# A decoder block: the mixer's products ordered by distance, 36 columns for 40, and its sums made in halves

### What is the reference?

```python
kv = jnp.einsum('bhil,bhjl->bijhl', k_, v_)          # k_ = v_ = context: kv[i,j] == kv[j,i]
kv_f = jnp.fft.rfft(kv, n=fft_size)
kernel_f = jnp.fft.rfft(ssm_kernel, n=fft_size)
y = jnp.fft.irfft(kv_f * kernel_f, n=fft_size)[..., :L]   # causal convolution along l (512)
out = y + kv * D[None, None, None, :, None]
out = jnp.einsum('bijhl,bhil->bjhl', out, q_)        # q_ = layer norm of x
```

### What was edited?

The number of columns a group falls from 40 to 36: distances 0 to 3 keep 8 products each, distance 4 keeps 4. The products are laid out distance first, channel second. VectorE's three products become four. Its reduction becomes two additions of halves (8 rows to 4, 4 rows to 2), and GpSimd adds the last two rows, one head and a bit later, through a new two-buffer tile `pairs_of` and the semaphores `halved` and `paired`. GpSimd's and VectorE's loops have their first and last turns written out.

```diff
--- before.py
+++ after.py
@@ -30,8 +30,9 @@
 PAIRS = DIAGS * MD
 MW = MD + DIAGS - 1
 MIRROR = DIAGS - 2
-SPILL = MIRROR * MD
-TERMS = (MD + MIRROR) * MD
+SPOT = MD + MIRROR
+TERMS = MD * SPOT
+USED = PAIRS - MD // 2
 NX, F = 8, 352
 FC = (F + P - 1) // P
 FLAST = F - (FC - 1) * P
@@ -119,7 +120,8 @@
         KV = 4
         kv = at("kv", [P, KV, EC * B, PAIRS], 128)
         qe = at("qe", [P, 2, EC * B, MW], 64)
-        terms_at = at("terms", [P, SPILL + EC * B * TERMS], 148)
+        pairs_of = at("pairs_of", [P, 2, EC * B, 2, MD], 67)
+        terms_at = at("terms", [P, EC * B * TERMS], 148)
         kern_sb = at("kern_sb", [MH, KPAD], 180)
         skip_c = at("skip_c", [MH, 1], 201.5)
 
@@ -248,6 +250,7 @@
         strip_in = [sem(f"strip_in{r}") for r in range(NS)]
         kv_ready, qe_ready = sem("kv_ready"), sem("qe_ready")
         y_full, y_read, mixed = sem("y_full"), sem("y_read"), sem("mixed")
+        halved, paired = sem("halved"), sem("paired")
 
         x2T_full, x2_ready = sem("x2T_full"), sem("x2_ready")
         ln3 = {k: sem(f"ln3_{k}") for k in ("stats", "aggr", "var", "rstd", "out")}
@@ -521,10 +524,16 @@
                 if free:
                     pool.wait_ge(y_full, h - KV + 1)
                 c = cx[:, :, bass.ds(h, 1), :].squeeze(2)
-                pool.tensor_tensor(kv[:, r, :, :].rearrange("p n (i d) -> p n i d", d=DIAGS),
-                                   c[:, :, 0:MD].unsqueeze(3).to_broadcast([P, EC * B, MD, DIAGS]),
-                                   windows(c, [[MW * MH, EC * B], [1, MD], [1, DIAGS]]),
+                pool.tensor_tensor(kv[:, r, :, :].rearrange("p n (d i) -> p n d i", d=DIAGS),
+                                   c[:, :, 0:MD].unsqueeze(2).to_broadcast([P, EC * B, DIAGS, MD]),
+                                   windows(c, [[MW * MH, EC * B], [1, DIAGS], [1, MD]]),
                                    ALU.mult).then_inc(kv_ready, 1)
+
+            def outputs(h, r):
+
+                pool.wait_ge(paired, h + 1)
+                pool.tensor_tensor(mixer_rows(h), pairs_of[:, r % 2, :, 0, :], pairs_of[:, r % 2, :, 1, :],
+                                   ALU.add).then_inc(mixed, 1)
 
             def low_parts(e, m):
 
@@ -536,13 +545,22 @@
                 if h == KV - 1:
                     pool.wait_ge(qx_ready, TILES)
                 products(h, h, False)
-            with pool.Fori(1, MH // KV) as i:
+            for h in range(KV, 2 * KV):
+                products(h, h - KV, True)
+                if h > KV:
+                    outputs(h - KV - 1, (h - KV - 1) % 4)
+                if h % 2 == 0:
+                    low_parts(0, h % 4 // 2)
+            with pool.Fori(2, MH // KV) as i:
                 for r in range(KV):
                     products(KV * i + r, r, True)
+                    outputs(KV * (i - 1) + r - 1, (r - 1) % 4)
                     if r % 2 == 0:
                         low_parts(i - 1, r // 2)
-            for m in range(2):
-                low_parts(NX - 1, m)
+            for h in range(MH - KV - 1, MH):
+                outputs(h, h % 4)
+                if h - (MH - KV - 1) in (1, 3):
+                    low_parts(NX - 1, (h - (MH - KV - 1)) // 2)
 
 
             for t in range(TILES):
@@ -952,35 +970,50 @@
 
 
 
-            def contract(h, r):
-                y = convolved(r)[:, :, 0:PAIRS].rearrange("p n (i d) -> p n i d", d=DIAGS)
+            def contract(h, r, free):
+                y = convolved(r)
+                whole = y[:, :, 0:MD * (DIAGS - 1)].rearrange("p n (d i) -> p n d i", i=MD)
                 q = qe[:, r % 2, :, :]
                 z = terms_at[:, :]
 
-                def spots(start, dims):
-
-                    return windows(z, [[TERMS, EC * B]] + dims, SPILL + start)
+                def spots(row, at, shape):
+
+                    return windows(z, [[TERMS, EC * B]] + shape, row * SPOT + at)
 
                 dve.wait_ge(qe_ready, h + 1)
                 dve.wait_ge(y_full, h + 1)
 
-                dve.tensor_tensor(spots(0, [[MD, MD], [1, DIAGS]]), y,
-                                  windows(q, [[MW, EC * B], [1, MD], [1, DIAGS]]), ALU.mult)
-                dve.tensor_tensor(spots(MD + DIAGS, [[MD, MD], [MD + 1, MIRROR]]), y[:, :, :, 1:1 + MIRROR],
-                                  q[:, :, 0:MD].unsqueeze(3).to_broadcast([P, EC * B, MD, MIRROR]), ALU.mult)
-                dve.tensor_tensor(spots(DIAGS - 2 * MD, [[MD, MIRROR], [MD + 1, MIRROR]]),
-                                  y[:, :, MD - MIRROR:MD, 1:1 + MIRROR],
-                                  q[:, :, MD - MIRROR:MD].unsqueeze(3).to_broadcast([P, EC * B, MIRROR, MIRROR]),
+                dve.tensor_tensor(spots(0, 0, [[SPOT, DIAGS - 1], [1, MD]]), whole,
+                                  windows(q, [[MW, EC * B], [1, DIAGS - 1], [1, MD]]), ALU.mult)
+                far = MD // 2
+                dve.tensor_tensor(spots(DIAGS - 1, 0, [[far, 2], [1, far]]),
+                                  y[:, :, USED - far:USED].unsqueeze(2).to_broadcast([P, EC * B, 2, far]),
+                                  windows(q, [[MW, EC * B], [far, 2], [1, far]], far), ALU.mult)
+                dve.tensor_tensor(spots(DIAGS, 1, [[SPOT + 1, MIRROR], [1, MD]]), whole[:, :, 1:1 + MIRROR, :],
+                                  q[:, :, 0:MD].unsqueeze(2).to_broadcast([P, EC * B, MIRROR, MD]), ALU.mult)
+                dve.tensor_tensor(spots(DIAGS, 1 - MIRROR, [[SPOT + 1, MIRROR], [1, MIRROR]]),
+                                  whole[:, :, 1:1 + MIRROR, MD - MIRROR:MD],
+                                  q[:, :, MD - MIRROR:MD].unsqueeze(2).to_broadcast([P, EC * B, MIRROR, MIRROR]),
                                   ALU.mult).then_inc(y_read, 1)
                 dve.wait_ge(y_read, h + 1)
                 carry()
-                dve.tensor_reduce(mixer_rows(h), spots(0, [[MD, MD], [1, MD]]), AX.X, ALU.add).then_inc(mixed, 1)
-                dve.wait_ge(mixed, h + 1)
+                half = MD // 2
+                dve.tensor_tensor(spots(0, 0, [[SPOT, half], [1, MD]]), spots(0, 0, [[SPOT, half], [1, MD]]),
+                                  spots(half, 0, [[SPOT, half], [1, MD]]), ALU.add).then_inc(halved, 1)
+                dve.wait_ge(halved, h + 1)
+                if free:
+                    dve.wait_ge(mixed, h - 1)
+                half = MD // 4
+                dve.tensor_tensor(pairs_of[:, r % 2, :, :, :], spots(0, 0, [[SPOT, half], [1, MD]]),
+                                  spots(half, 0, [[SPOT, half], [1, MD]]), ALU.add).then_inc(paired, 1)
+                dve.wait_ge(paired, h + 1)
 
             dve.wait_ge(qx_ready, TILES)
-            with dve.Fori(0, MH // NS) as i:
+            for h in range(NS):
+                contract(h, h, h >= 2)
+            with dve.Fori(1, MH // NS) as i:
                 for r in range(NS):
-                    contract(NS * i + r, r)
+                    contract(NS * i + r, r, True)
 
 
             def normalise(t):
@@ -1337,9 +1370,9 @@
                     pe.wait_ge(y_read, h - 1)
                 for lo in range(EC):
                     for m in range(lo + 1):
-                        mm = pe.matmul(convolved(r)[:, B * lo:B * lo + B, 0:PAIRS],
+                        mm = pe.matmul(convolved(r)[:, B * lo:B * lo + B, 0:USED],
                                        strip[:, r, P * (lo - m):P * (lo - m) + P],
-                                       kv[:, r, B * m:B * m + B, :],
+                                       kv[:, r, B * m:B * m + B, 0:USED],
                                        start=(m == 0), stop=(m == lo))
                 mm.then_inc(y_full, 1)
```

### Where does the old version spend its time?

One profiled execution on the slowest core, in us unless ns is written; L12 is line 12 of the kernel. 1 busy time (PEld: TensorE's weight loads), 2 busy tenths in 40 slices (PEclk: granted clock), 3 DMA queues, 4 the chain that ended last, 5 costly groups with the idle time before them and its releaser, 6 DMA issues.

```text
span 1012.2 us, 16736 instructions
## 1 busy us (share of the span) xinstructions
PE 886.8 (88%) x5125; PEld 683.9 (68%) x5126; DVE 617.1 (61%) x1845; ACT 325.0 (32%) x912; POOL 306.3 (30%) x346
## 2 busy tenths in 40 slices
PE   3989998999999987699998895957999999999991
PEld 3877777777777865466655563647787878787870
DVE  6676877687785866399999999965222222222220
ACT  3463645454454554011111221310222222222220
POOL 4100100000100000466666652213345444544421
PEclk9998999899898986799999997975999999999996
DMA  9000000000000060255665652988266676534326
GB/s 343 7 2 1 2 1 3 0 0 0 0 2 1 2 250 1 99 201 200 243 216 212 212 202 118 321 304 337 52 165 183 162 218 173 118 72 74 62 41 186
DMA packets 34194, 121.14 MB, mean 120 GB/s; under 512 B 4256, under 2 KB 4256, under 8 KB 33440
## 3 DMA queue, kind: packets, MB, share of 16 engines
q1 hardware_dynamic: 25408, 100.07, 27.2%
q0 software_dynamic: 8736, 20.45, 10.5%
HBM read 78.75 MB, written 45.96 MB: 123 GB/s over the span
## 4 chain that ended last, share of the span: by engine, by line
PE 56%; DVE 30%; issue 8%; ACT 2%; POOL 1%; DMA 1%; DVEq 1%; POOLq 0%; ACTq 0%
PE ps L1178 15%; PE ps L1441 15%; PE ps L1461 10%; DVE QX L977 7%; DVE terms L967 5%; DVE terms L969 5%; PE ps L1235 4%; PE ps L1248 3%; PE ps L1434 2%; DVE terms L971 2%; DVE sc L855 2%; PE ps L1188 1%; PE ps L1452 1%; PE ps L1262 1%; ACT sc L658 1%
## 5 line engine op out<-in xcount | busy, mean ns | idle before, releaser
L1340 PE MATMUL ps<-kv,strip 128*128 128x320 f32 x640 | 180.8, 439 | 15.7 <-DVE terms L971 15.0
L1441 PE MATMUL ps<-whl,xgTh 128*128 x624 | 169.6, 354 | 3.2 <-DVE xgTl L1131 1.6
L1340 PEld LDWEIGHTS ps<-kv,strip 128*128 128x128 f32 x640 | 120.4, 192 | 76.1 <-issue 24.8
L1441 PEld LDWEIGHTS ps<-whl,xgTh 128*128 128x128 f32 x624 | 109.0, 191 | 21.6 <-issue 21.6
L658 ACT ACTIVATE sc<-sc,nm 128x128 f32<-128x128 f32 (+1 forms) x256 | 112.8, 445 | 22.5 <-DVE nm L843 22.2
L1461 PE MATMUL ps<-wd,guT 128*128 (+1 forms) x234 | 107.1, 593 | 0.8 <-DVE guT L1140 0.8
L1441 PE MATMUL ps<-whl,xgTl 128*128 x312 | 101.3, 325 | 0.0
L1138 DVE COPY guT<-ps 128x256 f32<-128x256 f32 x39 | 16.6, 425 | 135.7 <-PE ps L1452 135.7
L465 POOL TENSOR_TENSOR rs<-ve,mhalf 128x2 f32<-128x2 f32 x16 | 11.4, 712 | 267.1 <-DVE ve L806 267.1
L1235 PE MATMUL ps<-kT,qT 32*128 32x128 f32 (+1 forms) x512 | 70.6, 366 | 15.5 <-DVE mx L839 15.5
L524 POOL TENSOR_TENSOR kv<-cx 128x1280 f32 (+1 forms) x32 | 74.3, 2333 | 23.2 <-PE ps L1340 22.7
(11 more groups left out here) (172 smaller groups left out, 1657.4 us busy)
## 6 DMA issues: line engine op xcount, KB each, us to landing
whl<-split_weights SPq DMA_DIRECT2D x32, 704.0 KB, 5.8
split_weights<-xhi SPq DMA_DIRECT2D x16, 704.0 KB, 3.2
split_weights<-xlo SPq DMA_DIRECT2D x16, 704.0 KB, 5.2
strip<-kern_rows SPq DMA_DIRECT2D x32, 256.0 KB, 4.6
cx<-ctx_rev SPq DMA_DIRECT2D x1, 6144.0 KB, 18.1
wd<-w_down SPq DMA_DIRECT2D x8, 768.0 KB, 11.2
xraw<-w_up SPq DMA_DIRECT2D x8, 704.0 KB, 4.2
xraw<-w_gate SPq DMA_DIRECT2D x8, 704.0 KB, 4.1
```

Of the source, the lines that this page charges most:

```text
L1340: mm = pe.matmul(convolved(r)[:, B * lo:B * lo + B, 0:PAIRS], strip[:, r, P * (lo - m):P * (lo - m) + P], kv[:, r, B * m:B * m + B, :], st ...
L1441: mm = pe.matmul(ps[:, bank_w, 0:F], rows[:, r % 2, c, :], whl[:, bass.ds(e, 1), m, part, F * c:F * c + F].squeeze(1), start=(c == 0 and i ...
```

### How fast was the old version?

| | |
|---|---|
| median of 3 runs | 1013.92 us (1012.62 to 1014.06) |
| the profiled execution | 1013.98 us, span 1012.2 us |
| TensorE matmul busy | 886.8 us (88%) |
| VectorE busy | 617.1 us (61%) |
| GpSimd busy | 306.3 us (30%) |
| the mixer | about 430 to 627 us of the span |
| in it, 480 to 530 us, busy | PE 45.59, VectorE 47.13, ScalarE 10.00, GpSimd 30.95 us; granted clock 1.00 |
| GpSimd's `low_parts`, 16 times | 3183 ns each |

### What was expected?

VectorE was taken to bound the mixer: products and additions of 5.35 us, plus a 0.15 us wait less some overlap, about 5.4 us a head instead of 6.15. 23 us saved, less 1, gave 992 us, 8 times in 10 between 983 and 1004.

### What happened to the run time?

The edit cost 1.5% of the run time.

The changed kernel takes 1029.41 us (1028.23 to 1029.72, 4 runs) against 1013.99 for the kernel before (4 runs): the ratio is 1.0149 with a 95% interval of 1.0131 to 1.0167. It is 15.4 us slower. The forecast was 992 us.

The account below looks back on a forecast made before the run.

Parts of the forecast that it names:

- VectorE sets the pace in the mixer: Mixer: VectorE is busy for nearly all of a 6.15 us head; TensorE needs 5.62 us, then waits for it.
- The products, at 1.27 + 0.49 + 1.0 + 0.6: VectorE in the mixer: predicted times per head for products of 1,024, 256, 768 and 288 elements, in us.
- the line on which the other instructions were put: VectorE price: about 1.0 ns an element over 0.25 us, from a 2,048-element addition and a 1,280-element product.
- The additions, at 1.27 + 0.72 us: VectorE in the mixer: predicted times per head for the new additions of 1,024 and 512 elements.
- TensorE at 5.1 us a head: Mixer matmuls: 288 columns streamed for 320, 5.62 x 0.9 = 5.1 us, under VectorE's 5.4.
- GpSimd near 4.5 us a head: Mixer: GpSimd's products, low parts and 256 new additions (about 0.5 us) together stay near 4.5 us a head.
- Less than 1 us exposed by the last head's addition: Mixer's end: only the last head's GpSimd addition is exposed, under 1 us; what follows moves along unchanged.
- 32 heads times 0.72 us: Mixer saving: 32 heads x 0.72 us = 23 us, less 1, giving about 992 us.
- The way to the other side: Mixer: 768-element product stays 1.54 us, VectorE's additions run at half speed; head 7 us, kernel about 1,030; slower 0.06.

### Why was the prediction wrong?

The main cause of the 15.4 us: the two additions that replace VectorE's reduction read both operands from SBUF, and such an instruction and one of GpSimd take turns: whichever is issued second waits until the other's instruction has ended. Alone the additions take 1.22 and 0.69 us; in the changed kernel their means are 1.75 and 1.75 us. That is 1.59 us a head too much, 51 us in 32 heads, against the 36 us that the change would save without it ((6.17 - 5.05) x 32, 5.05 us being a head of the changed kernel in which nothing met). With GpSimd's products and low parts cut to 8 elements each the changed kernel takes 975.89 us; the same cut in the kernel before leaves it at 1016.29, beside 1015.0. And the kernel before, with its one-operand reduction made into a two-operand addition of the same size and the same time alone, rises from 1014.24 to 1035.71 us.

Step by step:

- That VectorE sets the pace in the mixer, at 6.15 us a head: right, before and after.
- The products, at 1.27 + 0.49 + 1.0 + 0.6 = 3.36 us: they took 1.23 + 0.41 + 0.95 + 0.45 = 3.04, so this term was 0.32 us too high. That the 768-element product would fall from 1.54 us to the line on which the other instructions were put, about 1.0 ns an element over 0.25 us, once its output lay in adjacent runs of eight was right (0.95 us); so did the 288-element one, from 0.67 to 0.45, whose runs are still of three elements but are written adjacent. This points to the 36 bytes between the elements written, and not to the shortness of the runs, as what had cost time; but q's operand is read in another order too, and neither was tried by itself.
- The additions, at 1.27 + 0.72 us: here the prediction failed. Their price came from an instruction with two SBUF operands in another stage (the split of the attention weights, 2,048 elements, 2286 ns), which ran four times and was never issued well into a GpSimd instruction. As a time alone it holds: 1.22 and 0.69 us are the least times. Beside GpSimd's products and low parts the same instructions took up to 3.36 and 3.54 us, 3.50 us a head together instead of 1.99. The trace of the kernel before has a sign of it, on GpSimd's side. Of its eight additions of 1,024 elements in the attention stage seven take 2.40 us, and the first, issued while VectorE's split was in flight, 4.28; it ends 2.22 us after that split. The DMA engines were also busier then, so by itself this is a hint and no proof:

```profile
13.60 2.28 DVE L888 TENSOR_TENSOR wlo<-wraw,whi 128x2048 fp32r<-128x2048 f32 x1
13.82 4.28 POOL L471 TENSOR_TENSOR X<-X,bo_b 128x1024 f32<-128x1024 f32 x1
...
71.69 2.40 POOL L471 TENSOR_TENSOR X<-X,bo_b 128x1024 f32<-128x1024 f32 x1 [24.94 <-DVE hn L811]
```

- TensorE at 5.1 us a head: right. Its twenty matmuls take 5.09 us, and where nothing is held up it is as near to being the limit as VectorE: with GpSimd quiet a head takes 5.03 us and TensorE is busy for 49.69 of 50 us.
- GpSimd near 4.5 us a head, below the pace: right alone (2.32 + 1.59 + 0.72 = 4.6 us), but a share of its time was the wrong measure. What counts is how often a two-operand instruction of VectorE is issued while one of GpSimd's is in flight, or the other way round.
- Less than 1 us exposed by the last head's addition, and the rest moving along unchanged: right. The first addition behind the mixer comes 14.4 us later, and the stages behind it take 385.1 us for 383.9.
- The sum itself, 32 heads times 0.72 us, where 0.72 is what was left of a head of 6.15 us at 5.4 us: two small slips are in it. The same line gives 0.76 us for 512 elements and not 0.72, and 6.15 less 5.4 is 0.75; each is worth about 1 us, and in opposite directions.
- The way to the other side, two-operand additions at half speed beside GpSimd and a kernel of 1,030 us: the time was met within 1 us, partly by chance. It was given together with an unchanged 768-element product, which didn't happen, and as a slower rate, while the traces show waits for an instruction in flight: the same addition of 512 elements takes 0.69, 2.69 or 3.53 us by what it meets. Nor do its own terms give its time: 0.54 us for the product and 1.99 for the additions, upon 5.4, make a head of 7.9 us, and a head of 7 us would make a kernel of 1,041 us. Its chance of 6% was far too low for a loss that comes back in three heads of every four: the reduction that the change takes out reads one operand and was never stretched, and both additions that it puts in read two.

The Trainium skill's "SBUF — State Buffer", section "Who interferes with whom", says that a VectorE instruction with two SBUF inputs contends with a GpSimd instruction that reads SBUF, and that `tensor_reduce` on trn2 never contends. It calls the shared pair of ports an exclusive lock and says, there of VectorE's two-port modes, that whoever issues first has the pair for the whole instruction. The traces agree, and show the same of instructions with two SBUF inputs: 2.69 us for an addition of 0.69 us that was issued 1.15 us after a GpSimd product, 3.30 us for that product of 2.32, and reductions that stay within 2285 to 2287 ns in the kernel before.

By the runs, the sum should have read: 3.04 for the products, 1.91 for the additions, about 0.1 us for waits, and 1.59 for meetings with GpSimd, which gives 6.6 us a head against 6.17. With the sums made by one one-operand reduction over neighbours, in place of both additions and GpSimd's, the kernel took 991.14 us, the forecast's 992 within 1 us: the forecast described a kernel in which nothing meets. That it came so near is partly luck, as this kernel's work is 3.04 us of products and 2.29 of reduction where the forecast had 3.36 and 1.99. The change as it stands would have come out lower without meetings, 36 us below the kernel before and not 22, and with GpSimd quiet it did, at 975.89 us.

Undoing the halves alone doesn't repair it. With one reduction again in place of the additions, down the rows of the new layout, 44 bytes from term to term, the kernel took 1035.21 us, since the reduction then needs 3.73 us instead of 2.29. The distance-first order, which makes the products fast, is what makes the plain reduction slow. The last addition, the one given to GpSimd, is well placed: moved to VectorE it took the kernel to 1066.47 us, where a third two-operand instruction, 0.43 us alone, took 1.57 us in the mean.

How the meetings fall, and so whether they cost 51 us or some other sum, depends on when GpSimd's instructions are issued. That wasn't tried: no run moved them in time while keeping them whole.

### What carries over to other kernels?

Before one reduction on VectorE is made into additions, count the operands that each instruction reads from SBUF and look at what GpSimd does in the same stretch: with two of them the price is the time alone plus the wait for the GpSimd instruction in flight, and each instruction can pay it once. So several short ones lost more here than one long one: per head, one addition of 2,048 elements lost 0.76 us (3.05 in the mean for 2.29), the two of 1,024 and 512 lost 1.59, and three of 1,024, 512 and 256 lost 2.17. These are three different kernels, in which GpSimd's instructions fall at different times. A duration may be borrowed from another stage only if the neighbour engine is as busy there. And look at the least and the greatest time and the mean of a group, as a median of 694 ns stood beside a mean of 1751.

### What did the runs show of the hardware?

- VectorE's reduction of 2,048 float32 takes 2.29 us over neighbours and 3.73 us with 44 bytes from element to element, 0.70 ns an element more. The two orders differ in nothing but the reads. Writes seem to have a like surcharge: the 768-element product took 1.54 us with 36 bytes between the elements written and 0.95 us with runs of eight adjacent ones, though its reads changed with it. The Trainium skill's "SBUF — State Buffer", section "Door 1: The DMA port swizzle (why `[64,N]` ≈ `[32,N]`)", has a note that each access to a new 16-byte line pays a penalty, with four float32 as the free step; both rows agree in direction, at steps of 11 and 9 elements.
- GpSimd is held up just as VectorE is: its products of 2.32 us took 3.34 us in the mean beside 2,048-element two-operand additions, up to 4.38.
- GpSimd's time doesn't follow from the number of elements alone: the product of 1,280 takes 2.32 us (1.8 ns an element), the attention stage's addition of 1,024 takes 2.40 (2.3 ns), and the mixer's new addition of 256 takes 0.72 (2.8 ns) where I had estimated 0.5 from the product. No run tried what makes the difference.
